# Update phase of a graph layer: the 128-row query operand of a head is loaded in four transfers of 32 rows

### What does this kernel compute?

```python
qn = _normalize(q) * (scale * temperature)
kv_mod = jnp.einsum('bhni,bhnj,bhne->bhije', kn, kn, vN)
...
y = A * jnp.einsum('bhni,bhnj,bhije->bhne', qn, qn, kv_mod) + scale ** 2 * Bc * jnp.einsum('bhnd,bhde->bhne', qn, kv) + scale ** 4 * Cc * vsum
y_norm, y = (y[..., :1], y[..., 1:])
y = y / y_norm
x = x + _L0_gnn_ref(...) + _L0_mix_ref(xn[None], ...)[0]
```

### Which lines change?

Each `head_a` load becomes four transfers, one for each line, of 32 partitions by the same row. The bytes and rows are the same. The semaphore counts that wait for the loads follow, from 3 transfers a head to 6. It holds for the 48 wide heads and for the 8 narrow ones of `load_few`.

```diff
-                    sp.dma_start(to_a, bass.AP(tensor=qT_d.tensor, offset=qT_d.offset + at, ap=[[N, LINES], [N, HD], [1, width]])).then_inc(landed, 16)
+                    for line in range(LINES):
+                        sp.dma_start(to_a[line * HD:(line + 1) * HD, :],
+                                     bass.AP(tensor=qT_d.tensor, offset=qT_d.offset + at + line * N, ap=[[N, HD], [1, width]])).then_inc(landed, 16)
...
-                    act.wait_ge(head_in[b], 48 * (g // 2 + 1))
+                    act.wait_ge(head_in[b], 16 * (2 + LINES) * (g // 2 + 1))
...
-                    act.wait_ge(few_in, 16 * 7 * PAIRS)
+                    act.wait_ge(few_in, 16 * (2 * (2 + LINES) + 1) * PAIRS)
```

More of the change, by code:

```diff
@@ L1487, in head @@
                     b = 2 * (g % 2) + k
-                    dve.wait_ge(head_in[b], 48 * (g // 2 + 1))
+                    dve.wait_ge(head_in[b], 16 * (2 + LINES) * (g // 2 + 1))
                     dve.wait_ge(s["heads_spread"], 2 * g + k + 1)
@@ L1493, in few_heads @@
                 def few_heads():
-                    dve.wait_ge(few_in, 16 * 7 * PAIRS)
+                    dve.wait_ge(few_in, 16 * (2 * (2 + LINES) + 1) * PAIRS)
                     dve.wait_ge(s["few_spread"], 1)
```

### Where does the old version spend its time?

The page is one execution under the profiler, slowest core; times in us unless marked ns, Lnnn a source line. Parts: engine busy times, 40 slices in busy tenths (PEclk is TensorE's granted clock), DMA queues, the critical chain, the costliest instruction groups (busy, mean ns, idle before and its releaser), DMA issues. The chain is left out here.

```text
span 1708.9 us, 26460 instructions
## 1 busy us (share of the span) xinstructions
PE 1528.9 (89%) x7494; PEld 886.4 (52%) x7495; DVE 1081.3 (63%) x2151; ACT 639.5 (37%) x1217; POOL 577.1 (34%) x643
## 2 busy tenths in 40 slices
PE   5899998699999999999869999999996099999686
PEld 3344443233333333333356777777774099999632
DVE  5888888256666666666546687878776534444266
ACT  1232222244444444444424545454542022323232
POOL 3000000377777777777500010101012411111274
PEclk9999999699999999999979999999997599999855
DMA  3222222498887888888566676666641487222154
GB/s 104 72 86 86 88 91 71 177 304 263 265 262 252 260 265 264 264 261 261 181 146 148 143 164 160 165 160 163 161 108 66 140 271 252 71 71 71 62 149 133
DMA packets 161527, 285.37 MB, mean 167 GB/s; under 512 B 28712, under 2 KB 94621, under 8 KB 161453
## 3 DMA queue, kind: packets, MB, share of 16 engines
q1 hardware_dynamic: 109596, 143.96, 30.0%
q0 software_dynamic: 42640, 132.14, 24.6%
q10 hardware_dynamic: 9216, 8.39, 1.6%
HBM read 238.71 MB, written 45.69 MB: 166 GB/s over the span
## 5 line engine op out<-in xcount | busy, mean ns | idle before, releaser
L783 POOL DMA_INDIRECT e_hid<-proj_kept,n_src x416 | 396.0, 952 | 410.7 <-issue 405.3
L798 PE MATMUL e_ps_h<-n_w1b,e_attr 128*128 128x512 f32 x832 | 393.6, 611 | 25.9 <-DVE e_hid L910 14.1
L910 DVE TENSOR_TENSOR e_hid<-e_ps_h,e_hid 128x1024 f32<-128x1024 f32 x207 | 252.6, 1223 | 150.8 <-PE e_ps_h L798 98.0
L942 ACT ACTIVATE e_hid<-e_hid 128x1024 f32<-128x1024 f32 x207 | 218.6, 1056 | 296.7 <-DVE e_hid L910 295.1
L798 PEld LDWEIGHTS e_ps_h<-n_w1b,e_attr 128*128 128x128 f32 x832 | 148.1, 190 | 274.0 <-issue 165.1
L1692 POOL DMA_INDIRECT rows_kept<-u_z,u_row x50 | 50.2, 1003 | 415.9 <-DVE u_row L1603 386.5
L1958 ACT ACTIVATE m_hT<-m_ps_h,w_b 128x128 f32<-128x128 f32 x256 | 73.1, 368 | 197.5 <-PE m_ps_h L1919 197.5
L1919 PEld LDWEIGHTS m_ps_h<-m_zT,m_w_tile 128*128 128x128 f32 x1024 | 125.9, 194 | 4.9 <-DVE m_zT L1986 1.7
L1195 PE MATMUL u_ps_h<-u_xT,v_w 128*128 128x128 f32 (+1 forms) x800 | 125.6, 281 | 2.2 <-issue 1.2
L1919 PE MATMUL m_ps_h<-m_zT,m_w_tile 128*128 128x128 f32 x1024 | 126.6, 277 | 1.0 <-DVE m_zT L1986 1.0
L1928 PE MATMUL m_ps_y<-w_w,m_hT 128*128 x512 | 120.9, 379 | 0.0
(11 more groups left out here) (310 smaller groups left out, 1974.4 us busy)
## 6 DMA issues: line engine op xcount, KB each, us to landing
e_attr<-in_attrT SPq DMA_DIRECT2D x34, 768.0 KB
u_head_b<-qT_kept SPq DMA_DIRECT2D x96, 256.0 KB
w_w<-in_ew SPq DMA_DIRECT2D x32, 512.0 KB, 5.7
u_head_a<-qT_kept SPq DMA_DIRECT2D x48, 256.0 KB
m_z<-rows_kept ACTq DMA_DIRECT2D x64, 128.0 KB, 2.1
outs_kept<-m_y POOLq DMA_DIRECT2D x64, 128.0 KB, 2.2
e_hid<-proj_kept,n_src POOLq DMA_INDIRECT x416, 4.2
proj_kept<-a_proj SPq DMA_DIRECT2D x24, 256.0 KB, 2.0
```

The source lines that it names most:

```text
L783: nc.gpsimd.indirect_dma_start(out=hid[slot][0:r, lane, :], out_offset=None, in_=d["proj"][:, :], in_offset=bass.IndirectOffsetOnAxis(ap=c ...
L798: last = nc.tensor.matmul(ps_h[j][0:r, lane % 2, :], attr[p][:, at:at + r], w1b[:, :], start=True, stop=True)
L910: last = nc.vector.tensor_tensor(hid[slot][:, 2 * j:2 * j + 2, :], ps_h[j][:, :, :], hid[slot][:, 2 * j:2 * j + 2, :], ALU.add)
L942: last = nc.scalar.activation(hid[slot][:, 2 * j:2 * j + 2, :], hid[slot][:, 2 * j:2 * j + 2, :], ACT.Relu)
```

### How long did it take before?

| what | value |
|---|---|
| time, median of 3 runs | 1715.64 us (1712.71 to 1718.48) |
| the profiled execution's own time, and its span | 1710.87 us, 1708.9 us |
| PE, DVE, ACT busy over the span | 1528.9, 1081.3, 639.5 us |
| stretch of the span that the update phase takes | about 860 to 1300 us |
| issues of `head_a` by SyncE (L1130) | 56, median 556 ns |

### What was expected?

TensorE was taken to set the pace in the steady update phase, busy 98.71 of 100 us. The kernel's 1715.6 us plus a 6.4 us wait at the phase's end gave 1722 us, between 1714 and 1729 us.

### What happened to the run time?

The kernel now needs 0.66% more time.

The changed kernel takes 1725.91 us (median, 1721.19 to 1728.96) where the kernel before takes 1714.43 us (1711.38 to 1721.45) in the same comparison. The ratio is 1.0066, with a 95% interval of 1.0048 to 1.0084: about 11 us slower. The profiled execution after has a span of 1727.0 us (1728.93 us as a time), one of the longer of the changed kernel, against 1708.9 us before (1710.87 us as a time, one of the shorter), so the two traces lie 18 us apart where the medians lie 11.

The account below looks back on a forecast made before the run.

Parts of the forecast that it names:

- More issues on SyncE's queue, nothing to see of it in the steady tiles.: Steady update tiles: 1.7 to 1.8 us more issue time per tile fits SyncE's several idle us, unseen by TensorE.
- A narrow head costs 0.85 to 0.9 us more to issue, so the spread of the last nodes comes 7 us later.: End of update phase: eight heads' back-to-back loads, four short issues costing 1.45 us instead of 0.6, delay ScalarE's spread.
- TensorE has a slack of 0.6 us between the aggregate of the last tile and its first layer, and so waits about 6.4 us.: Last tile: aggregate ready at 1280.78, first layer starts at 1281.37, so TensorE waits about 6.4 us for the late spread.
- Nothing behind it gives that back.: Behind the last tile's wait: the 6.4 us is not recovered and goes whole into the kernel time.
- The wide loads land long after their issue because the DMA engines work off a backlog, so TensorE should not see their split.: Steady tiles: transfers land late behind a DMA backlog, engines moving data 66% of the time, so TensorE sees no cost.
- its strongest way to the other side: Loads issue in 0.15 us and spread better, end unmoved, part of 12.3 us returns: about 1713 us; faster 0.09, within 0.3% 0.32.

### Why the forecast got the sign right and came near the size by luck

The main cause is shown. Splitting the 8 narrow loads of the last 53 nodes makes the loop in which SyncE issues them 9.4 us longer. TensorE waits for them, 7.85 us in one piece and 1.36 us in another, comes to its gate products 9.3 us later, and then runs at half clock for some 26 us, which costs about 11 us more. With these 8 loads put back and the other 48 left split, a loss of 11 us becomes a gain of 8 (1707.14 us, ratio 0.9953 to the kernel before). The forecast was 1722 us, a loss of 6.4 us; the time is 1725.91 us, a loss of 11 us by the ratio.

- *More issues on SyncE's queue, nothing to see of it in the steady tiles.* Right for the steady tiles: 98.69 of 100 us busy after, 98.71 before, and from the aggregate of the eighth tile to that of the last both traces take the same to 0.6 us.
- *A narrow head costs 0.85 to 0.9 us more to issue, so the spread of the last nodes comes 7 us later.* The mechanism was right, the price was too low. It was taken from a transfer issued in 0.31 us, the shortest in sight; the one right behind that takes 0.44 us. Split issues take 0.42 us each, so a head costs 1.86 us with gaps instead of 0.6, and the loop of all the last loads takes 25.0 us instead of 15.6. Counted from the start of the second layer of the tile before the last, ScalarE's spread began 0.80 us ahead of it and now begins 8.51 us behind it, 9.3 us later.
- *TensorE has a slack of 0.6 us between the aggregate of the last tile and its first layer, and so waits about 6.4 us.* The slack was not there. Between the aggregate (a product of TensorE that VectorE finishes) and that layer TensorE has its gate products (of the mixture's gate), which wait for the same aggregate: before the change they began 0.10 us after it was ready, and TensorE had idled 0.84 us ahead of them. All of the delay goes through, 9.3 us in the traces. With the clock held up by extra products, the late loads alone are worth about 9 us in the times too (ratio 1.0004, against 0.9953 with the narrow loads put back).
- *Nothing behind it gives that back.* True, but the step stopped there and put what lies behind it at nothing, and about 11 us lie there: the half clock. With extra products in the stall that left no gap over 0.5 us, and the loads as late as in the change, the clock stayed at 1.00, the groups of four products of the last tile's first layer took 0.61 us instead of 1.06, and the kernel took 1714.91 us, as the kernel before does. The kernel before had the price in its trace already: its first aggregate, behind an idle time of 8.51 us, takes 2.07 us, that of the eighth tile 1.16.
- *The wide loads land long after their issue because the DMA engines work off a backlog, so TensorE should not see their split.* Wrong. The transfers landed late because of the pattern of 4 by 32, not because of the bytes. With one transfer of 128 rows that follow one another in its place, the same bytes, that transfer lands 6.0 us after its issue and the tail behind it 6.4 us instead of 12.4. The mean DMA share of 66% did not show it. That few of the 16 engines carry such a pattern fits this, and is not shown. The forecast had this as its strongest way to the other side, and thought that it would come together with cheaper issues (0.15 us); the landing part came true and was worth about 8 us in the first tiles, the cheap issues did not come (0.42 us).

In ratios to the kernel before, the kernel with only the wide loads split has 0.9953, the whole change with TensorE's idle time filled 1.0004, the whole change 1.0066. The three steps are the three terms: the wide loads -0.0047, the late narrow loads +0.0051, the half clock +0.0062, or -8, +9 and +11 us, each uncertain by 3 to 4 us. They add up to the change by their making; two other readings confirm them. With only the narrow loads split the kernel has 1.0107, so that the halves measured apart come to +0.0060, and the pair of traces has 9.3 us for the late loads and 10.8 us for the clock. The wide loads give less in that pair, 4 us, of which 3.3 lie in the first eight tiles. Another 3 us there depend on whether the clock falls behind a wait of 2.90 us, and it did in the change's trace and not in that of the kernel with the narrow loads put back.

That the sum of the forecast came within 4 us is luck: it left out a loss of about 11 us and a gain of about 8, which have opposite signs, and made the loss that it had 3 us too small.

The Trainium skill, "TensorE: Matmul & The Clock Gate", section "What's actually happening", has the throttled clock as the default and says that activity releases it. The run of the whole change with the stall filled to the end, PEclk 1.00 where the change has 0.50, agrees.

### What carries over to other kernels?

Count issues where they run back to back ahead of a wait: on this queue a load in plain rows cost about 0.43 us to issue whether it had 32 rows or 128. So split a transfer that lands late where the queue has idle time, and keep it whole where the consumer waits for the last of a row of them (here, with the 48 wide loads split and the 8 narrow ones whole, 1707.14 us). Look at the first dimension of a transfer's pattern before blaming the bandwidth for a late landing. And price a stall of TensorE with the time that it runs slowly afterwards; here the slow stretch cost as much as the wait (10.8 and 9.3 us in the traces).

### What was not expected of the hardware?

- A transfer of 128 rows by 2 KB in a plain pattern is issued in 432 ns, one of 32 rows in 422 ns (medians), and the pattern of 4 by 32 takes 556 ns: in these loads rows hardly count, the pattern does.
- Transfers that are not changed land late too when the loads ahead of them in the queue have the pattern of 4 by 32: the store of `xr`, of plain rows, took 10.5 us before, 4.3 us after the change, and 5.3 us with plain 128-row loads.
- Two gaps of 1.75 and 1.81 us, 1.1 us of work apart, were followed by half clock just as one of 7.85 us was; extra products that left these gaps in TensorE's stall brought nothing (ratio 1.0068), extra products without gaps brought 11 us.
- A gap of one length does not always have one price: behind the same wait of 2.90 us at the start of the phase sixteen products took 5.62 us, partly at half clock, in the trace of the change, and 3.63 us, at full clock, in that of the kernel with the narrow loads put back.
